# An adaptive-layernorm block: opening rows in column tiles of 32, one load queue, a mask in four quarters, a new stage order

### What is the reference?

```python
# x: (2, 1024, 512); c: (2, 512); wmod: (512, 6*512)
mod = (silu(c) @ wmod).reshape(2, 6, 1, 512)
sa, ca, ga, sb, cb, gb = (mod[:, i] for i in range(6))
ga, gb = [(2 * (g >= 0) - 1) * maximum(abs(g), 0.25) for g in (ga, gb)]
h = layernorm(x) * (1 + ca) + sa
x = x + ga * attn(h)   # conv of 3 taps 512->384, q,k,v to 16 heads of 64, causal softmax
                       # in blocks of 128, output product, projection 128->512
h = layernorm(x) * (1 + cb) + sb
x = x + gb * ffn(h)    # base product + top-2 of 16 experts of rank 64
```

### Which lines change?

Each batch's silu column is repeated 16 times to 32 columns, so that a row product fills a column tile of 32; rows of two or three kinds go to neighbouring tiles of one PSUM bank (row 0: two tiles; row 2: the same row in two tiles; row 3 does what rows 3, 4 and 5 did). The shift products become one stage of 12 matmuls with 384 moving columns in three tiles, and a second stage that turns the result into columns. The bias rows of the feed-forward part use four tiles, whose sum is made by the spreading product. The mask is written by four 64x64 matmuls a unit in place of two 128x128 ones. Loads that ScalarE issued move to SyncE's queue behind the first transposes, and the second chunk of x is loaded behind the modulation weights. SCHEDULE is another order of the same kinds of stages.

```diff
-            for i in range(2):
-                sp.dma_start(xa[:, i], xin[i]).then_inc(ld_xa[i], 16)
+            sp.dma_start(xa[:, 0], xin[0]).then_inc(ld_xa[0], 16)
             for c in range(DC):
                 sp.dma_start(wma[:, c, 0:2, :], wmod_v[:, c, 0:2, :]).then_inc(ld[f"wma{c}"], 16)
+            sp.dma_start(xa[:, 1], xin[1]).then_inc(ld_xa[1], 16)
             sp.dma_start(cw_raw[:, 0], cw_in[:, 0]).then_inc(ld["cw0"], 16)
...
+                    if j == 0:
+                        for i in range(1, 3):
+                            sp.dma_start(cw_raw[:, i], cw_in[:, i]).then_inc(ld[f"cw{i}"], 16)
                     if j == 1:
+                        for i in range(3):
+                            sp.dma_start(pw_raw[:, i], pw_in[:, i]).then_inc(ld[f"pw{i}"], 16)
...
-                    if j == 0:
-
-                        for n in range(1, 3):
-                            act.dma_start(cw_raw[:, n], cw_in[:, n]).then_inc(ld[f"cw{n}"], 16)
-                        for n in range(3):
-                            act.dma_start(pw_raw[:, n], pw_in[:, n]).then_inc(ld[f"pw{n}"], 16)
...
-                            nc.tensor.matmul(S[0][1][0:NB, :], silT[:, 0, k * NB:(k + 1) * NB], held[:, k, 1, :],
-                                             start=k == 0, stop=k == DC - 1)
-                        ins = nc.tensor.matmul(m_bank(stage)[0:NB, :], silT[:, 0, k * NB:(k + 1) * NB], held[:, k, n % 3, :],
-                                               start=k == 0, stop=k == DC - 1)
+                        for i, m in enumerate([(0, 1), (), (2, 2), (0, 1, 2)][n]):
+                            ins = nc.tensor.matmul(m_bank(stage)[QUAD * i:QUAD * (i + 1), :], silw[:, k, :], held[:, k, m, :],
+                                                   start=k == 0, stop=k == DC - 1)
...
+                elif s == "vb" and n == 0:
+
+                    for i in range(3):
+                        pe.wait_ge(ld[f"cw{i}"], 16)
+                    pe.wait_ge(m_done, max(M_USE["cols", 0, 0] + 1, m_before(stage)))
+                    for c in range(DC):
+                        for i in range(3):
+                            ins = nc.tensor.matmul(m_bank(stage)[QUAD * i:QUAD * (i + 1), 0:TAPS * P],
+                                                   shift[:, c, :], cw_raw[:, i, c].rearrange("p t w -> p (t w)"),
+                                                   start=c == 0, stop=c == DC - 1)
                     ins.then_inc(m_full, 1)
                 elif s == "vb":
-                    pe.wait_ge(ld[f"cw{n}"], 16)
-                    pe.wait_ge(m_done, max(M_USE["cols", 0, 0] + 1, m_before(stage)))
+                    pe.wait_ge(m_done, max(M_USE["vb", 0, 0] + 1, m_before(stage)))
                     for tap in range(TAPS):
-                        for c in range(DC):
-                            ins = nc.tensor.matmul(m_bank(stage)[:, tap * NB:(tap + 1) * NB], cw_raw[:, n, c, tap, :],
-                                                   modT[:, 0, c, :], start=c == 0, stop=c == DC - 1)
+                        ins = nc.tensor.matmul(m_bank(stage)[:, tap * 3 * NB:(tap + 1) * 3 * NB], vb_rows[:, tap, :],
+                                               sel[0:3 * QUAD, 0:3].rearrange("p q b -> p (q b)"), start=True, stop=True)
                     ins.then_inc(m_full, 1)
                 elif s == "fbias":
...
                     for c in range(DC):
-                        ins = nc.tensor.matmul(m_bank(stage)[0:NB, :], modT[:, 2, c, :], bs_raw[:, c, :],
-                                               start=c == 0, stop=c == DC - 1)
+                        ins = nc.tensor.matmul(m_bank(stage)[QUAD * c:QUAD * (c + 1), :],
+                                               shift[:, c, :], bs_raw[:, c, :], start=True, stop=True)
...
                     for h in range(2):
-                        nc.tensor.matmul(S[i % len(S)][h][:], ident16[:], mask[:].rearrange("p h k -> p (h k)"), start=True, stop=False)
+                        for g in range(2):
+                            rows = slice(DH * (g ^ h), DH * (g ^ h) + DH)
+                            nc.tensor.matmul(S[i % len(S)][h][DH * g:DH * (g + 1), :].rearrange("p (q k) -> p q k", q=4),
+                                             ident16[rows, rows], mask[rows, h].unsqueeze(1).broadcast_to([DH, 4, P]),
+                                             start=True, stop=False)
```

More of the change, by code:

```diff
@@ L64, in bass_adaln_block @@
     SCHEDULE = """
[L65 to L74, removed]
@@ L105, in bass_adaln_block @@
-        fb:6:1 hs2:7:0 gh:6:1 lr:7:0 ro:7:0 rw:7:0 G:7:0 gbb:7:0 gh:7:0 G:7:1 fl:6:1 fb:7:0 gh:7:1 fl:7:0 fb:7:1
-        fl:7:1
+        na:0:0 sil:0:0 halo:0:0 nb:0:0 hs:0:0 na:1:0 row:0:0 cols:0:0 nb:1:0 hs:1:0 sp:0:0 halo:1:0 sp:0:2 vb:0:0
+        c:0:15 sp:0:1 c:0:9 vb:0:1 sp:0:3 c:0:15 sp:0:4 c:0:15 sp:0:5 c:0:6 qk:0:2 c:0:12 qk:0:0 na:2:0 qk:0:5
+        sp:0:6 qk:0:1 row:0:2 c:0:15 nb:2:0 c:0:3 qk:0:4 c:0:15 pick:0:1 c:0:3 pick:0:0 hs:2:0 na:3:0 qk:0:7 qk:0:6
+        s:0:0 m:0:0 c:1:3 pj:0:0 c:1:3 e:0:0 row:0:3 c:1:3 halo:2:0 c:1:3 nz:0:0 c:1:9 qk:0:3 v:0:1 c:1:15 s:0:1
@@ new lines, in bass_adaln_block @@
+        m:0:1 cols:0:1 ph:0:0 qk:1:1 qk:1:0 c:1:24 nb:3:0 c:1:3 e:0:1 pick:0:2 nz:0:1 c:1:3 pj:0:1 v:0:0 c:1:6 s:0:2
+        m:0:2 ph:0:1 v:0:3 bias:0:0 sp:0:7 v:0:2 c:1:3 e:0:2 c:1:9 nz:0:2 c:1:3 pick:0:3 c:1:9 pv:0:0 c:1:6 qk:1:5
+        c:1:6 s:0:3 hs:3:0 m:0:3 ph:0:2 halo:3:0 qk:1:3 qk:1:2 qk:1:4 fbias:0:0 e:0:3 nz:0:3 v:1:3 pv:0:1 qk:1:7
+        qk:1:6 s:1:0 m:1:0 c:2:3 ph:0:3 pv:0:2 c:2:3 pick:0:4 c:2:6 sp:0:8 e:1:0 c:2:12 nz:1:0 c:2:3 na:4:0 c:2:15
+        v:1:2 s:1:1 pv:0:3 c:2:6 m:1:1 c:2:9 xr:0:0 c:2:3 ph:1:0 pick:0:5 c:2:6 sp:0:10 sp:0:9 e:1:1 c:2:3 nz:1:1
@@ new lines, in bass_adaln_block @@
+        m:3:2 c:4:6 pv:3:0 c:4:3 ph:3:1 c:4:6 qk:4:0 qk:4:5 fb:1:0 pr:2:1 e:3:2 pr:2:0 nz:3:2 v:4:2 qk:4:4 G:1:1
+        hs:6:0 s:3:3 m:3:3 qk:4:2 ph:3:2 l2a:2:0 qk:4:3 fl:1:0 gh:1:1 c:5:3 e:3:3 pv:3:1 c:5:6 l2b:2:0 halo:6:0
+        c:5:6 s:4:0 nz:3:3 fb:1:1 na:7:0 c:5:3 m:4:0 ph:3:3 hs2:2:0 c:5:12 qk:4:6 c:5:3 e:4:0 nb:7:0 fl:1:1 c:5:3
+        pv:3:2 nz:4:0 v:4:3 pv:3:3 gbb:2:0 qk:4:7 v:4:0 s:4:1 m:4:1 ph:4:0 qk:5:1 v:4:1 wo:3:0 lr:2:0 c:5:18 xr:3:0
+        e:4:1 c:5:3 ro:2:0 c:5:3 nz:4:1 s:4:2 c:5:6 m:4:2 c:5:6 rw:2:0 pr:3:0 ph:4:1 qk:5:0 pv:4:0 pr:3:1 c:5:3
@@ new lines, in bass_adaln_block @@
+        e:4:2 c:5:9 G:2:0 c:5:3 nz:4:2 c:5:6 gh:2:0 qk:5:4 c:5:12 qk:5:5 c:5:3 hs:7:0 G:2:1 s:4:3 m:4:3 fb:2:0
+        ph:4:2 l2a:3:0 pv:4:1 qk:5:3 qk:5:6 e:4:3 nz:4:3 qk:5:7 fl:2:0 ra:0:3 pv:4:2 s:5:0 m:5:0 ph:4:3 qk:5:2
+        c:6:15 halo:7:0 fb:2:1 c:6:9 gh:2:1 c:6:3 e:5:0 c:6:3 l2b:3:0 nz:5:0 c:6:3 hs2:3:0 c:6:3 s:5:1 m:5:1 pv:4:3
+        ph:5:0 gbb:3:0 v:5:0 v:5:1 e:5:1 fl:2:1 v:5:3 lr:3:0 s:5:2 nz:5:1 ro:3:0 m:5:2 rw:3:0 ph:5:1 G:3:0 xr:4:0
+        c:6:3 v:5:2 qk:6:0 c:6:12 e:5:2 nz:5:2 c:6:12 wo:4:0 c:6:9 fb:3:0 gh:3:0 qk:6:1 pr:4:1 pr:4:0 s:5:3 m:5:3
@@ new lines, in bass_adaln_block @@
+        pv:5:0 ph:5:2 G:3:1 c:6:3 qk:6:5 l2a:4:0 c:6:3 qk:6:4 pv:5:1 e:5:3 fl:3:0 nz:5:3 c:6:3 gh:3:1 s:6:0 fb:3:1
+        c:6:3 l2b:4:0 c:6:3 m:6:0 c:6:12 sp:0:14 ra:0:4 gbb:4:0 ph:5:3 c:6:3 hs2:4:0 c:6:6 e:6:0 fl:3:1 nz:6:0
+        sp:0:15 qk:6:7 v:6:1 qk:6:3 pv:5:2 ra:0:5 s:6:1 m:6:1 ph:6:0 qk:6:2 c:7:12 qk:6:6 c:7:3 sp:0:16 c:7:6 pv:5:3
+        fb:4:0 e:6:1 c:7:3 xr:5:0 lr:4:0 nz:6:1 ro:4:0 c:7:9 s:6:2 m:6:2 c:7:3 rw:4:0 ph:6:1 wo:5:0 v:6:0 G:4:0
+        v:6:2 c:7:6 e:6:2 c:7:9 pr:5:0 c:7:3 nz:6:2 pr:5:1 c:7:15 gh:4:0 c:7:3 s:6:3 G:4:1 m:6:3 pv:6:0 qk:7:5
@@ L107, in bass_adaln_block @@
+        fb:6:0 G:6:0 pv:7:2 pv:7:3 gh:6:0 wo:7:0 xr:7:0 pr:7:0 pr:7:1 G:6:1 l2a:7:0 gh:6:1 fl:6:0 fb:6:1 l2b:7:0
+        hs2:7:0 lr:7:0 gbb:7:0 ro:7:0 rw:7:0 G:7:0 fl:6:1 fb:7:0 gh:7:0 G:7:1 gh:7:1 fl:7:0 fb:7:1 fl:7:1
     """
@@ L141, in bass_adaln_block @@
     N_MOD = len(M_USE)
-    N_CONST, N_PICK = 9, 3
+    QUAD = 32
+    N_CONST, N_SEL = 12, 3
     C_COND = 3 + 3 * NC + 1
@@ L218, in bass_adaln_block @@
         ident16 = put("ident16", [P, P], BF16)
-        mask = put("mask", [P, 4, P], BF16)
-        pick = put("pick", [NB, NB, P], F32)
+        mask = put("mask", [P, 2, P], BF16)
+        sel = put("sel", [P, 4, NB], F32)
+        selsum = put("selsum", [P, NB], F32)
+        silw = put("silw", [P, DC, QUAD], F32)
+        shift = put("shift", [P, DC, QUAD], F32)
         iota = put("iota", [P, E], F32)
@@ L334, in bass_adaln_block @@
                    ffn_split(arw, raw_ar, 1, (ld["raw"], 96))]
-        M_BANK = {("row", 0, 0): S[0][0], ("cols", 0, 0): W[0], ("vb", 0, 0): W[1], ("vb", 0, 1): F,
-                  ("vb", 0, 2): S[0][0], ("pick", 0, 0): S[0][1], ("pick", 0, 1): S[0][0], ("bias", 0, 0): W[0]}
+        M_BANK = {("row", 0, 0): S[0][0], ("cols", 0, 0): W[0], ("vb", 0, 1): W[1], ("pick", 0, 0): S[0][0],
+                  ("pick", 0, 1): S[0][1], ("bias", 0, 0): W[0]}
         w_bank = lambda stage: W[W_USE[stage] % len(W)]
@@ L452, in _ @@
```

(74 more changed lines are left out.)

101 lines of the change are left out of this document (45 added, 56 removed).

### What did one profiled run look like?

How to read it: one execution, slowest core, us unless ns; L and a number is a source line. 1 busy time by engine, 2 the same in 40 slices (tenths; PEclk the granted TensorE clock), 3 DMA queues, 4 the chain that set the end, 5 groups by cost and what they waited for, 6 DMA issues and landing times.

```text
span 509.3 us, 11073 instructions
## 1 busy us (share of the span) xinstructions
PE 457.3 (90%) x4116; PEld 289.5 (57%) x4148; DVE 355.2 (70%) x673; ACT 302.4 (59%) x974; POOL 268.7 (53%) x315
## 2 busy tenths in 40 slices
PE   3899999989999898899999999999998988775686
PEld 0586555645767755584767576656765744442332
DVE  4295868967997999679948696599789558425120
ACT  2272566856896976577776685768676647411100
POOL 4002254531353888387638754675668538447431
PEclk9768999988999999999999999999999999898779
DMA  8898134852276575643945664556447366641361
GB/s 324 278 308 324 37 89 100 234 126 42 42 138 133 124 156 127 135 106 63 186 88 143 123 107 104 125 104 138 105 84 139 70 125 107 109 118 44 59 104 41
DMA packets 144857, 65.03 MB, mean 128 GB/s; under 512 B 134690, under 2 KB 134946, under 8 KB 144420
## 3 DMA queue, kind: packets, MB, share of 16 engines
q1 hardware_dynamic: 143940, 61.16, 53.0%
q10 hardware_dynamic: 864, 3.16, 1.7%
HBM read 26.56 MB, written 4.19 MB: 60 GB/s over the span
## 4 chain that ended last, share of the span: by engine, by line
PE 56%; DVE 12%; POOL 9%; DMA 9%; issue 7%; ACT 3%; SPq 3%; POOLq 0%; ACTq 0%; DVEq 0%
PE F L942 13%; PE C L1034 13%; PE C L942 10%; PE S L1075 3%; PE W L1092 3%; PE F L971 3%; DMA xb<-in_x_dram 3%; DVE p L857 2%; DMA gT<-g 2%; PE W L942 2%; DVE qk L837 2%; POOL xb L583 2%; POOL prob L545 2%; PE S L1069 1%; POOL xb L540 1%
## 5 line engine op out<-in xcount | busy, mean ns | idle before, releaser
L1034 PE MATMUL C<-hT,cw 128*128 128x256 f16 x864 | 111.5, 280 | 0.4 <-DVE qk L837 0.4
L545 POOL TENSOR_TENSOR prob<-prob,rinv 128x1024 f32<-128x1024 f32 x32 | 61.8, 1931 | 70.4 <-DVE rinv L862 70.3
L1034 PEld LDWEIGHTS C<-hT,cw 128*128 128x128 f16 x864 | 83.7, 100 | 21.5 <-issue 4.4
L942 PE MATMUL F<-btw,gT 128*128 128x512 f16 x384 | 87.8, 386 | 7.5 <-DMA gT<-g 7.5
L667 ACT ACTIVATE prob<-S,nms 128x128 f32<-128x128 f32 x256 | 90.1, 378 | 6.5 <-DVE p L857 5.5
L638 ACT ACTIVATE qk<-C,bqk 128x256 f16<-128x256 f32 x128 | 52.6, 481 | 28.4 <-PE C L942 27.9
L942 PEld LDWEIGHTS F<-btw,gT 128*128 128x128 f16 x384 | 37.6, 100 | 53.6 <-DMA gT<-g 9.7
L837 DVE SCALAR_TENSOR_TENSOR qk<-C,bqk,qk 128x256 f16<-128x256 f32 x128 | 54.2, 472 | 8.4 <-ACT qk L638 8.2
L857 DVE SCALAR_TENSOR_TENSOR p<-prob,p 128x1024 f16<-128x1024 f32 x32 | 50.5, 1579 | 7.8 <-ACT p L676 7.6
L667 ACT ACTIVATION_READ_ACCUMULATOR prob<-S,nms 128x1 f32 x256 | 55.6, 217 | 0.0
L942 PE MATMUL F<-bsw,h 128*128 128x512 f16 x192 | 48.3, 405 | 8.0 <-DVE ob L936 7.8
(11 more groups left out here) (172 smaller groups left out, 757.0 us busy)
## 6 DMA issues: line engine op xcount, KB each, us to landing
xa<-in_x_dram SPq DMA_DIRECT2D x8, 512.0 KB, 4.3
xb<-in_x_dram SPq DMA_DIRECT2D x8, 512.0 KB, 5.0
out_dram<-xb SPq DMA_DIRECT2D x16, 256.0 KB, 2.2
wmb<-in_wmod_dram SPq DMA_DIRECT2D x1, 3072.0 KB, 18.2
raw<-in_cw_dram SPq DMA_DIRECT2D x3, 768.0 KB, 5.0
wma<-in_wmod_dram SPq DMA_DIRECT2D x4, 512.0 KB, 7.0
bt_raw<-in_btw_dram SPq DMA_DIRECT2D x2, 1024.0 KB, 8.2
cw_raw<-in_cw_dram ACTq DMA_DIRECT2D x2, 768.0 KB, 7.0
```

The lines of the kernel that those rows point to most:

```text
L545: nc.gpsimd.tensor_tensor(prob[:], prob[:], rinv[:, i % 2].unsqueeze(2).broadcast_to([P, 8, P]), ALU.mult).then_inc(p_normal, 1)
L942: ins = nc.tensor.matmul(dst, stat(a), mov(b), start=first and i == 0, stop=last and i == 2)
L1034: ins = nc.tensor.matmul(bank_c[:, 0:CH], cw[:, i, a, c, tap, :], hT[:, j % 2, b, c, OWN - 1 + tap:OWN - 1 + tap + CH], start=step == 0, s ...
```

### How long did it take before?

| | before |
|---|---|
| median of 3 runs | 508.31 us |
| profiled execution, its own time | 511.09 us |
| profiled execution, span | 509.3 us |
| TensorE busy | 457.3 us (90%) |
| VectorE busy | 355.2 us (70%) |
| ScalarE busy | 302.4 us (59%) |
| GpSimd busy | 268.7 us (53%) |
| DMA moved | 65.03 MB |

### What happened to the run time?

New time over old: 0.9644, so faster.

The changed kernel took 492.97 us (median of 6, 489.25 to 495.12) against 509.87 us for the kernel before in the same rounds (507.48 to 512.79): a ratio of 0.9644, 95% interval 0.9599 to 0.9689, that is 16.9 us less. Timed once more it had 0.9619 (0.9564 to 0.9674).

The account below looks back on a forecast made before the run. TensorE was taken to bound the kernel almost everywhere the change acts. Terms of -6, -2, -5, -1.5 and -6 us made 20 us of TensorE time, 15 us reaching the end: 493 us, range 482 to 503.

Parts of the forecast that it names:

- Rows 3 to 5: Three fp32 row products, counted on half the time: from 10.8 to about 5.4 us, entered as -5 us.
- the bias rows: Bias rows of the feed-forward part: from 3.6 to about 2 us, -1.5 us.
- The opening: Paired row products and joint shift products, held up by later weight loads: first convolution near 24.5 us, -6 us.
- The third set of shift products: Shift products for all three thirds done at once, so the third set goes: -2 us.
- The mask: Mask matmuls of the attention, 12.1 us in 32 units, to half: -6 us.
- What reaches the end: Of 20 us of TensorE time, 15 us reach the end; some becomes waits or a lower clock.
- The stated way to the slow side: Tiles sharing an fp32 or mask stream run one after another: mask +12 us, row 2 +3.6, time near 519 us.

### Why was the prediction right, and which of its terms were not?

The forecast of 493 us and the measured 492.97 agree, and the mechanism it named is the main cause: TensorE bounded the kernel (90% busy), and its work fell from 457.3 to 433.3 us, chiefly because fp32 products that fill few columns of the array now run beside each other in column tiles. The row, shift and bias products took about 41 us of TensorE before and 20.1 after, 21 of the 24.0 us. This is shown twice: the kernel before with these products alone took 503.44 us (ratio 0.9854), and the changed kernel with the very same matmuls issued tile by tile, so that they overlap less, took 501.24 us, 8 to 9 us more. But about half of the 16.9 us that were gained needs the new stage order as well, which the forecast did not price, and several terms of its sum were mis-sized and cancelled. That the two times agree this closely is luck.

- **Rows 3 to 5 (three row products that became one stage in three tiles), forecast -5.4 us: measured -7.2** (10.8 to 3.6). I counted on pairs, as each fp32 matmul shows two records. All three tiles overlap: their passes start within 14 ns of each other. In the same way the bias rows gave 2.5 us and not about 1.5. The Trainium skill's page "TensorE: Matmul & The Clock Gate" (Part 3, Measured speedup vs the span model) has 2.38 times for three column tiles of 32; here, in a row of 24 fp32 passes, it was 3.0 times.
- **The opening, forecast -6 us: measured -3.8** (first convolution from 30.23 to 26.45; 25.4 in a second profiled execution). The tiles did their part, but TensorE then idled 5.4 us for the later convolution weights, and with a granted clock of 0.50 (1.2 GHz) the shift products took 5.34 us. With idle TensorE filled by other matmuls they took 2.71, at a granted clock of 1.00 (2.4 GHz) in that stretch. The forecast had read the chain of the opening before as TensorE work alone. In fact VectorE holds it from 17.38 to 19.72 us, and the two sets of shift products behind (5.25 and 5.12 us) ran at a clock of 0.50 too; the third set, at 1.00, took 2.58. How early the first convolution starts did not set the time either: with the column-tile products alone in the kernel before it started at 32.0 us and 7.5 us were gained, with the new order alone at 27.7 and nothing was. In the chain of the kernel before, and in its busy time by stretch (PE, PEld, DVE, ACT, POOL; clock, DMA share, GB/s):

```profile
17.38 0.68 DVE row_ab L767
18.05 0.60 DVE row_ab L768
18.65 0.91 DVE xa L757 x2
```

```profile
17.40:30.20 12.80, 10.97 (x57) 10.93 (x58) 7.68 (x16) 7.30 (x15) 0.92 (x2) 0.60 0.85 226
```

- **The third set of shift products, forecast -2 us: measured -2.0** (2.6 us gone, 0.6 new for turning the rows into columns).
- **The mask, forecast -6 us: nothing measurable in the whole time, about 3 us on TensorE.** Putting the old mask (two matmuls over the whole array in place of four quarters) back left the time at 492.27 us (ratio 0.9626 against 0.9644 and 0.9619). The step that failed was to read 12.1 us of busy time as the price of the mask and to halve it. The quarters stream 512 columns once in place of twice, 0.21 us less at 2.4 GHz, but the starts show one more change of the array's division ahead of them, of about 0.10 us, and one behind them that is 0.03 us longer than the one behind the old mask. From the matmul ahead to the first score matmul 637 ns became 545, a net 0.09 us a unit or 2.9 us in 32 units. The Trainium skill's page "TensorEngine Tiling (Array Packing)" (Key Properties) says that changing the tiling mode drains the engine; the trace agrees, at about 0.10 us a change. That these 2.9 us did not reach the end fits a wait that the changed kernel has near 140 us, for the reload of the convolution weights for the second batch. Only nine of the 32 units stand ahead of it, so it does not swallow the saving itself; it costs the quarters more than the old mask. TensorE idles 4.2 us there with the quarters, with its clock at half for 3.4 us behind that, against 1.65 us and a full clock with the old mask, and a lead of 1.5 us at the ninth unit becomes a lag of 2.6 at the tenth, of which 1.7 are won back by the last unit. That is one profile of each, and why the wait is longer with the quarters stays open. With that reload moved earlier the old mask did cost 4.0 us (493.27 against 489.30), with intervals that overlap.
- **What reaches the end, forecast three quarters of 20 us: measured 16.3 of 24.0 us** in the profiled executions. The part that was not priced at all was the stage order. With everything changed but the order the kernel took 501.30 us (0.980), 8 to 9 us more than with the new order at the same TensorE work (433.15 against 433.32 us busy). The freed time turns into idle time in the first 120 us: 12.4 us before the change, 27.3 with the change in the old order, 20.1 with the change in the new one. The new order is worth nothing by itself: the kernel before with it took 513.07 us (1.0038). So the order and the short products work together.
- **The loads** had no term of their own in the sum; with the old ones put back the kernel took 496.21 us (0.9696), 3 to 4 us more in the medians and barely resolved, with the first convolution 1.2 to 2.2 us later, as the first transposes took 10.30 us behind the weights.

The stated way to the slow side (tiles that run one after another, 519 us) did not occur. Some things stay open. With the reload of the convolution weights moved earlier, its wait was replaced by three others of 5.4 us together, and the time (489.30) is not told apart from the changed kernel's 490.15; filling idle TensorE in the opening with matmuls gave 487.33 us alone, with an interval that overlaps the changed kernel's, and nothing together with the early reload (489.29). Loading the later convolution weights ahead of the transposes started the convolution at 24.05 us and gained nothing, as VectorE's splits held the next step. So no version here is shown to beat the changed kernel, and the 16.9 us do not divide cleanly by part: removed one at a time, the order, the full overlap of the tiles and the loads cost 8 to 9, 8 to 9 and 3 to 4 us, which is more than the whole.

### What carries over to other kernels?

When several products each use few columns of the array, put them in neighbouring column tiles and issue them in turn, one step of every tile before the next step of any; the sequence alone was worth 8 to 9 us here. Here time freed early on the busiest engine became idle time unless the order of the work was made anew for it, so test an order together with the change it was made for; here it gave nothing alone. Before a group's busy time is divided, count its instructions against the program and read the starts of what stands around it.

### What did the hardware show that was not expected?

- Column tiles overlap in fp32 too: three tiles of 32 columns, 24 passes of 512 columns, took 3.6 us, which is what 8 passes took before, when they ran alone.
- Issued tile by tile, they still overlap in part. In row 3 the first four passes start alone (56.26, 56.72, 57.15 and 57.58 us), then those of the next tile start in step with the last four of the tile before (58.01 and 58.01, 58.43 and 58.46, ...), so that 24 passes took 7.1 us and not 10.8. The second tile did not wait for the first to end, but it did not start beside its first passes either.
- A change in how the array is divided has a price: about 0.10 us between matmuls over the whole array and quarters (starts 204 ns apart, of which the 256 columns of the one ahead are 107 at 2.4 GHz), and 0.13 us between quarters and the row tiles of the scores (342 ns, of which 512 columns are 213), where one from the whole array to these row tiles took 0.10 us (311 ns, of which 213 again). Two convolution matmuls of 256 columns without such a change start 110 ns apart.
